# A decoder block's value products, each divided into four quarters of 32 stationary columns

### What is the reference?

```python
# L0_attn: 16 heads of 16
attn = jax.nn.softmax(scores / np.sqrt(hd), axis=-1)
ctx = jnp.einsum('bhqk,bhkd->bhqd', attn, v)
...
# L0_xattn: the same for keys and values of 128, 64 and 32 positions
att = jax.nn.softmax(jnp.einsum('bqhd,bkhd->bhqk', qh, kh) * scale, axis=-1)
out = jnp.einsum('bhqk,bkhd->bqhd', att, vh).reshape(b, lq, e)
...
# L1_attn: o is the linear attention's output, 4 heads of 128
o = o * jax.lax.rsqrt(jnp.mean(o * o, axis=-1, keepdims=True) + EPS) * rms_w
```

### What does the change do?

A helper `in_groups` divides one product into four: quarter j takes stationary columns 32j to 32j+31 and writes output partitions 32j to 32j+31, with the same moved operand for all four. The value products of both attentions and the linear attention's sums of squares go through it. The results and where they lie stay the same.

```diff
+            def in_groups(bank, at, held, moved):
+
+                n = moved.shape[-1]
+                for j in range(4):
+                    rows_at = slice(32 * j, 32 * j + 32)
+                    m = pe.matmul(PS[rows_at, bank, at:at + n], held[:, rows_at], moved, start=True, stop=True)
+                return m
+
@@ a_av
                 for h in range(4 * g, 4 * g + 4):
                     n = min(AV_HEADS, H0 - h)
-                    m = pe.matmul(PS[:, own(t), h * VW:(h + n) * VW], pT[:, g, (h % 4) * P:(h % 4 + 1) * P],
-                                  va[:, t, h:h + n, :].rearrange("p h d -> p (h d)"), start=True, stop=True)
+                    m = in_groups(own(t), h * VW, pT[:, g, (h % 4) * P:(h % 4 + 1) * P],
+                                  va[:, t, h:h + n, :].rearrange("p h d -> p (h d)"))
                 m.then_inc(S["a_o_ps"], 1)
@@ x_av
                     o = (level * H0 // 2 + head) * VW
-                    k = pe.matmul(PS[:, bank, o:o + VW * max(1, 2 * level)], pT2[:, m % 4, i * P:(i + 1) * P], values,
-                                  start=True, stop=True)
+                    k = in_groups(bank, o, pT2[:, m % 4, i * P:(i + 1) * P], values)
                 k.then_inc(S["x_o_ps"], 1)
@@ g_sum
                 for h in range(H1):
-                    m = pe.matmul(PS[:, 5, t * H1 + h:t * H1 + h + 1], g_sq[t][:, h, :], ones[:, 0:1], start=True,
-                                  stop=True)
+                    m = in_groups(5, t * H1 + h, g_sq[t][:, h, :], ones[:, 0:1])
                 m.then_inc(S["g_ss_ps"], 1)
```

### Where does the old version spend its time?

One profiled execution on the slowest core, in us unless ns is written; L12 is line 12 of the kernel. 1 busy time (PEld: TensorE's weight loads), 2 busy tenths in 40 slices (PEclk: granted clock), 3 DMA queues, 4 the chain that ended last, 5 costly groups with the idle time before them and its releaser, 6 DMA issues.

```text
span 164.4 us, 3348 instructions; the slowest of 8 cores (163.2 to 164.4 us)
## 1 busy us (share of the span) xinstructions
PE 156.3 (95%) x1108; PEld 138.4 (84%) x1108; DVE 113.2 (69%) x353; ACT 97.3 (59%) x250; POOL 88.3 (54%) x126
## 2 busy tenths in 40 slices
PE   7999999999999999989999999999998999899773
PEld 6987989875857999779998999999996889798553
DVE  4439914847876955547974788988777689858581
ACT  3105886337699968545666577777484659342320
POOL 5207300965366642575565799999865632026450
PEclk9999999999999999999999999999999999999999
DMA  6799999999500980000000000000000000000001
GB/s 139 197 358 328 326 323 372 332 312 356 190 3 4 253 239 36 0 4 0 0 4 2 0 0 4 0 0 6 0 0 2 0 4 0 0 0 4 0 2 64
DMA packets 4241, 15.88 MB, mean 97 GB/s; under 512 B 992, under 2 KB 1408, under 8 KB 3200
## 3 DMA queue, kind: packets, MB, share of 16 engines
q1 hardware_dynamic: 4224, 15.66, 29.9%
HBM read 15.40 MB, written 0.26 MB: 95 GB/s over the span
## 4 chain that ended last, share of the span: by engine, by line
PE 75%; DVE 9%; ACT 7%; POOL 4%; issue 3%; DVEq 0%; POOLq 0%; ACTq 0%
PE PS L1329 19%; PE PS L999 14%; PE PS L1358 7%; PE PS L1195 6%; PE PS L1344 3%; PE PS L1076 3%; PE PS L1175 3%; PE PS L1006 3%; PE PS L1013 3%; PE PS L1153 3%; PE PS L1065 2%; PE PS L1046 2%; POOL on_chip_work L415 1%; PE PS L1054 1%; ACT on_chip_work L674 1%
## 5 line engine op out<-in xcount | busy, mean ns | idle before, releaser
L1329 PE MATMUL PS<-on_chip_halves 128*128 128x256 f32 x258 | 35.8, 288 | 0.1
L1329 PEld LDWEIGHTS PS<-on_chip_halves 128*128 128x128 f32 x258 | 32.8, 191 | 1.1 <-POOL on_chip_halves L505 0.3
L505 POOL TENSOR_TENSOR on_chip_halves<-on_chip_e_gu,on_chip_halves 128x512 fp32r<-128x512 f32 x16 | 21.5, 1346 | 6.1 <-ACT on_chip_halves L715 5.1
L425 POOL TENSOR_TENSOR on_chip_ln_rs<-on_chip_ln_varsb,on_chip_mhalf 128x1 f32<-128x1 f32 x12 | 6.7, 555 | 16.9 <-DVE on_chip_ln_varsb L1578 15.8
L1906 DVE SCALAR_TENSOR_TENSOR on_chip_X<-PS,on_chip_comb_sb,on_chip_X 128x256 f32<-128x256 f32 x34 | 15.0, 477 | 0.6 <-PE PS L1344 0.2
L816 ACT ACTIVATE on_chip_work<-PS 128x256 f32<-128x256 f32 (+1 forms) x22 | 8.4, 382 | 10.6 <-PE PS L1329 9.1
L1894 DVE TENSOR_TENSOR on_chip_work<-PS,on_chip_work 128x256 f32<-128x256 f32 (+1 forms) x22 | 9.3, 423 | 6.9 <-ACT on_chip_work L816 6.9
L613 ACT ACTIVATE on_chip_xnT<-PS 128x256 f32<-128x256 f32 x12 | 4.6, 382 | 15.7 <-PE PS L1013 15.6
L1358 PE MATMUL PS<-on_chip_halves 128*128 128x256 f32 x90 | 13.1, 283 | 0.0
L505 POOL TENSOR_TENSOR on_chip_halves<-on_chip_s_gu,on_chip_halves 128x512 fp32r<-128x512 f32 (+1 forms) x6 | 7.1, 1189 | 9.4 <-ACT on_chip_halves L715 8.9
L1358 PEld LDWEIGHTS PS<-on_chip_halves 128*128 128x128 f32 x90 | 11.8, 192 | 0.0
(11 more groups left out here) (227 smaller groups left out, 389.7 us busy)
## 6 DMA issues: line engine op xcount, KB each, us to landing
on_chip_e_gu<-e_gu SPq DMA_DIRECT2D x4, 1024.0 KB, 24.4
on_chip_e_dn<-e_dn SPq DMA_DIRECT2D x4, 512.0 KB, 26.2
on_chip_s_gu<-s_gu SPq DMA_DIRECT2D x1, 1408.0 KB, 16.5
on_chip_xw<-xw SPq DMA_DIRECT2D x1, 1024.0 KB, 9.8
on_chip_mw<-mw SPq DMA_DIRECT2D x1, 1024.0 KB, 13.5
on_chip_late<-l_vg SPq DMA_DIRECT2D x1, 1024.0 KB, 7.3
on_chip_s_dn<-s_dn SPq DMA_DIRECT2D x1, 768.0 KB, 18.3
on_chip_rows<-rows SPq DMA_DIRECT2D x1, 640.0 KB, 11.5
```

Of the source, the lines that this page charges most:

```text
L505: gp.tensor_tensor(half_of(wgu_low[b % NW], b), gate_up_of(b), half_of(wgu_high[b % NW].bitcast(F32), b), ALU.subtract).then_inc(S["w_low" ...
L1329: m = pe.matmul(ps, half_of(w[b % NW], b)[:, g, c, :], x[:, c, :, :].rearrange("p t k -> p (t k)"), start=(i == 0), stop=(i == len(steps) ...
```

### What were the times without the change?

| | |
|---|---|
| time, median of 2 runs (lowest, highest) | 191.23 us (190.15, 192.31) |
| time of the profiled execution | 166.09 us |
| its span, slowest core (all cores) | 164.4 us (163.2 to 164.4) |
| TensorE matmul busy | 156.3 us (95%), 1108 records |
| TensorE weight load busy | 138.4 us (84%), 1108 records |
| VectorE, ScalarE, GpSimd busy | 113.2, 97.3, 88.3 us |
| chain that ended last, TensorE's share | 75% |
| of it the lines of the value products (L1195, L1076) | 6%, 3% |
| granted TensorE clock | 1.000 on every core |

### What was predicted before the run?

The prediction took TensorE to bound the kernel where the change acts. Quarters at +4.8 us and switches at +2.8 us made +7.6 us profiled, about +9 us in timed runs: 200 us, range 185 to 226.

### What happened to the run time?

Change in run time: +1.8%.

In timed runs the changed kernel took 1.0181 times as long as the kernel before (95% interval 1.0134 to 1.0228): slower by about 3 us. The profiled execution of the changed kernel took 169.07 us.

A forecast was written before the change was run, and what follows sets the result against it.

The forecast's parts named there:

- TensorE bounds the kernel in the two attentions: Both attentions: TensorE is busy nearly throughout, the chain runs through these products, and one record costs about 105 ns.
- Four quarters take 80 + 50 = 130 ns in place of 105: All 192 divided records: 80 ns for one quarter alone plus 50 for the other three overlapping, 25 ns more each, +4.8 us.
- Each of some 20 runs of quarters costs a switch of 0.14 us: Behind each run of quarters, four transposes take 0.59 us instead of 0.45; over some 20 runs, +2.8 us.
- Few waits can absorb the added time: Most divided products lie on the chain, so the added time counts nearly in full: +7.6 us in the profiled execution.
- The prediction's best case: Divided products: column groups load and stream side by side, four quarters take 60 ns, 8.6 us off, switches 2.8 on, 184 us.
- The direction, slower: Whole kernel: predicted 200 us; slower by over 2% with chance 0.55, within 2% 0.22, faster by over 2% 0.23.

### Why was the prediction wrong?

The main cause: dividing the products made them cheaper, but it added 1152 instructions to TensorE's program (576 matmuls and as many weight loads), and TensorE ran out of them twice, for 0.8 to 2.5 us in the first attention on seven of eight cores and for 1.6 to 4.4 us in the second on all of them, because the next 16 KB of its program came late while bulk loads filled the DMA engines. Behind the second gap its clock fell to one half on every core, for 3.4 us (6.8 on one), and behind the first on the slowest core. With the loads moved away from these two places and all else kept, both gaps were gone and the median core took 160.8 us against 163.8 before, 0.98 in place of 1.010 (165.5 us; for the slowest core the changed kernel's ratio was 1.018); the same move in the kernel before did nothing (163.9 us).

- TensorE bounds the kernel in the two attentions, at about 105 ns a record: right of the kernel before. 8 records took 0.84 us.
- Four quarters take 80 + 50 = 130 ns in place of 105, together +4.8 us: wrong in sign, and the step that failed in the sum. They took 76 ns with 68 moved columns and 56 ns with 17 and 34 (0.61 and 0.45 us for 32 records). The 80 ns came from narrow products that all used the same column group, one behind the other, and the 50 ns from products packed by rows with 256 moved columns; products in four different column groups overlap in loads and streams down to 14 to 19 ns a record. All 192 together, by these two prices: 64 x 76 + 128 x 56 ns = 12.0 us in place of 20.2, so 8 us off where 4.8 us on was forecast. The Trainium skill says so of such tiles ("TensorEngine Tiling (Array Packing)", section "Key Properties"): different tiles can load weights and multiply in parallel. The trace agrees, with 14 ns.
- Each of some 20 runs of quarters costs a switch of 0.14 us, +2.8 us: the size was right. Four transposes behind quarters took 0.59 us, behind whole products 0.45, and the trace has 19 runs.
- Few waits can absorb the added time: not tested, as the products became cheaper; of a gain it was not true. With the gaps gone TensorE's busy time is 148.3 us on one core against 156.3, 8.0 less, but its span only 3.7 less (160.7 against 164.4); 4.3 us became waits. In the second attention ScalarE's exponentials and copies and the chains of the layer norms now end last: ScalarE has 13% of the chain that ended last, before 7%, and VectorE 12%, before 9%.
- The prediction's best case, quarters side by side in 60 ns and then a faster kernel at 184 us against 191: the condition came true (12.0 us over 192 is 62 ns), the time did not, since the forecast had no term for the instructions themselves: the wait for them was put at nothing without a reason. Their number was in it as records to be executed and not as bytes to be fetched.
- The direction, slower, came out by luck, for a reason that was not in the forecast, and at 1.018 where 200 against 191 us says 1.046. The interval, 1.013 to 1.023, leaves open whether the loss is over 2 per cent.

What the sum should have been, on the slowest core of the profiled execution: -3.7 us for products and switches net of ScalarE's limit; +1.2 us for the first gap (1.71 us, of which 0.52 stand there without it as a wait for ScalarE), +2.4 us for the second; +1.7 us for eight products at half clock (3.50 against 1.82 us) and +1.1 us for four (2.00 against 0.92 us). That is +2.7 us, with 167.3 - 164.4 = 2.9 us measured. The terms are read from single rows of different executions, and a row of seven transposes that was also slowed (1.47 us against 0.95 at full clock in the same kernel) would add 0.5 us, so the agreement is not closer than a microsecond.

That the low clock follows from the idle time was not tried by itself. For it speaks that with the loads moved, or with two halves in place of four quarters, no core at full clock showed a fall in the profiled execution. Against a simple rule speaks that six cores went through the first gap, of up to 2.49 us, without one, and that a core of the kernel before with its loads moved ran at 0.50 for 6.8 us behind an ordinary wait of 0.95 us. Its part seems large: in the timed runs the changed kernel's cores with a mean clock of 1.00 took 161.9 us in the median, less than the 163.8 of the kernel before, and those at 0.98 took 166.7. Whether the cores at 1.00 had the gaps is not on record; but with 64 instructions more in the warm-up, two cores with a gap of 1.1 and 1.3 us and no fall of the clock took 162.2 and 161.6 us.

### What carries over to other kernels?

Small products whose stationary operand is loaded for few moved columns gain from being divided over column groups, even where the instruction count grows fourfold: four quarters cost half of a whole product with 17 or 34 moved columns. But an instruction costs 64 bytes of fetch, and a burst of short ones uses up a 16 KB block in a few microseconds: count the instructions of such bursts, see where blocks begin, and keep bulk loads from lying there. Dividing in two only also avoided the gaps here, at 0.985 of the time before. A gap of TensorE that is marked "issue", or put down to an engine that had long been done, at the same record on every core, should be compared with the packets of the instruction queue before anything else.

### What did the runs show of the hardware?

- TensorE went on 1.1 to 1.6 us after the end of the instruction packet it needed, in the changed kernel and in the one with 64 instructions more in its warm-up; where the packet had ended about 1.5 us or more before the block was reached, there was no gap.
- The fetch of a block started 0.5 to 1.2 us after TensorE had begun the block before where the DMA engines were free (share 0.01 from 53 to 58 us, loads moved), and 3.9 to 6.8 us after it under bulk loads; the packet took about 1 us in both.
- Behind idle times of 1.6 to 4.4 us in the second attention the granted clock was 0.50 for 3.4 or 6.8 us on all eight cores; behind 0.8 to 2.5 us in the first it fell on one core of seven.
- 32 matmuls and 32 weight loads of 32 columns ran in 0.45 us, 7 ns an instruction.
- With 68 moved columns two halves of 64 columns cost 79 ns and four quarters of 32 cost 76; in the second attention, with fewer, they cost 67 to 78 and 56 ns.
